# A two-layer graph network on one core: loads, mask and counts of the preparation moved

## The diff under test

The index loads go from the queue of SyncE to that of ScalarE. The two first tiles of x are loaded in the preparation; the scratch space of the preparation moves from their buffer `xg` to the mask's buffer `same`. VectorE and TensorE do the list work ahead of the weight work. The mask is spread in seven pieces: the first (three groups) in the preparation, six more in rounds 3 to 8 of SyncE. The inverse counts are made in rounds 120 to 125 in place of rounds 0 and 1. The bound of the indirect transfers is put into a register once per use of GpSimd.

```diff
-        spare = xg[:, :, :, :].rearrange("p s j f -> p (s j f)")
+        same = sb("same", [P, SLOTS], BF16)
+        spare = same[:, 5 * G:5 * G + 48 * F].bitcast(F32)
...
-        FIRST = 3
+        MASK = [(0, 3 * G), (3 * G, 5 * G)] + [(g * G, min(g + 4, EG) * G) for g in range(5, EG, 4)]
+        MASK_ROUND = 3
+        PRELOAD = 2
...
             @block.sync                                   # preparation, after the weight loads
-                sp.wait_ge(consts, 1)
-                sp.dma_start(dst_g[...], ...)             # 14 loads of src and dst
...
+                for n in range(PRELOAD):
+                    sp.dma_start(xg[:, n].rearrange("p j f -> p (j f)"), node_rows(A["x"], n)).then_inc(x_in[n], 16)
                 sp.wait_ge(same_ready, 1)
                 sp.dma_start(same_line, same_g[0:EG, :]).then_inc(same_lined, 16)
                 sp.wait_ge(same_lined, 16)
-                for part, (a, b) in enumerate(((0, FIRST * G), (FIRST * G, SLOTS))):
-                    sp.dma_start(same[:, a:b], line[:, a:b].to_broadcast([P, b - a])).then_inc(same_in[part], 16)
+                a, b = MASK[0]
+                sp.dma_start(same[:, a:b], line[:, a:b].to_broadcast([P, b - a])).then_inc(same_in[0], 16)
+            @block.scalar
+                act.wait_ge(consts, 1)
+                act.dma_start(dst_g[...], ...)            # the same 14 loads
...
             @block.tensor                                 # preparation
                 pe.wait_ge(consts, CONSTS)
+                pe.wait_ge(lists_ready, 1)                # the three list transposes, from the end to here
...
             @block.vector                                 # preparation
-                dve.wait_ge(weights_in, W_LOADS)
-                dve.wait_ge(consts, CONSTS)
                 V.memset(eps[:, :], LN_EPS)
...
+                dve.wait_ge(consts, CONSTS)
+                dve.wait_ge(groups_in, 16 * 8)
+                V.tensor_tensor(same_g, dst_g, prev_g, ALU.is_equal).then_inc(same_ready, 1)
...
+                dve.wait_ge(dst_in, 16 * 6)
+                V.tensor_copy(listed[0], src_l)           # the list work, moved ahead
...
+                dve.wait_ge(weights_in, W_LOADS)
                 dve.wait_ge(prep_v, 1)
                 V.tensor_scalar(u_wide[:, :], u_wide[:, :], u_col[:, 0:1], None, ALU.add)
...
+        COUNT = L1 - 3                                    # first phase, L1 is 123
...
-                    if S.kind(n) is not None:
+                    if S.kind(n) is not None and n >= PRELOAD:
...
+                    if 1 <= at.i - MASK_ROUND + 1 < len(MASK):
+                        a, b = MASK[at.i - MASK_ROUND + 1]
+                        sp.dma_start(same[:, a:b], line[:, a:b].to_broadcast([P, b - a])).then_inc(same_in[min(at.i - MASK_ROUND + 1, 2)], 16)
-                    if at.i == 9:
+                    if at.i == COUNT + 8:                 # SyncE stores the inverse counts
...
-                    if at.i == 0:
+                    if at.i == COUNT:                     # VectorE: starts of the targets' runs
...
-                    if at.i == 1:
+                    if at.i == COUNT + 2:
                         dve.wait_ge(ends_done, 1)
...
+                    if at.i == COUNT + 3:
                         link(V.tensor_scalar(span_g, span_g, -1.0, 1.0, ALU.mult, ALU.add))
-                        link(V.reciprocal(span_g, span_g))
+                        link(V.reciprocal(span_g[:, 0:G // 2], span_g[:, 0:G // 2]))
+                    if at.i == COUNT + 4:
+                        link(V.reciprocal(span_g[:, G // 2:G], span_g[:, G // 2:G]))
+                    if at.i == COUNT + 5:
                         by_place = span_g[0:EG]
...
+                last_row = pool.to_reg(N - 1)             # GpSimd, both phases (ROWS - 1 for tables)
...
-                                             bounds_check=N - 1, oob_is_err=False).then_inc(xd_in[e], 16)
+                                             bounds_check=last_row, oob_is_err=False).then_inc(xd_in[e], 16)
```

More of the change, by code:

```diff
@@ L187, in build @@
         out_idx = sb("out_idx", [P, EG, J], I32)
-        same = sb("same", [P, SLOTS], BF16)
         inv_count = sb("inv_count", [P, 3, G])
@@ L283, in build @@
         same_ready, same_lined = sem("same_ready"), sem("same_lined")
-        same_in = [sem(f"same_in{s}") for s in range(2)]
-        FIRST = 3
+        same_in = [sem(f"same_in{s}") for s in range(3)]
+        MASK = [(0, 3 * G), (3 * G, 5 * G)] + [(g * G, min(g + 4, EG) * G) for g in range(5, EG, 4)]
+        MASK_ROUND = 3
+        PRELOAD = 2
+        by_group, one_row = "(g n) -> g n", "(a n) -> a n"
+        line = same_line.rearrange("g n -> (g n)").rearrange(one_row, a=1)
+        x_in = [sem(f"x_in{s}") for s in range(6)]
         chain = sem("chain")
@@ L307, in _ @@
                     sp.dma_start(bias_wide[0:96, i, :], row.to_broadcast([96, F])).then_inc(weights_in, 16)
-                sp.wait_ge(consts, 1)
+                for n in range(PRELOAD):
+                    sp.dma_start(xg[:, n].rearrange("p j f -> p (j f)"), node_rows(A["x"], n)).then_inc(x_in[n], 16)
+                sp.wait_ge(same_ready, 1)
+                sp.dma_start(same_line, same_g[0:EG, :]).then_inc(same_lined, 16)
+                sp.wait_ge(same_lined, 16)
+                a, b = MASK[0]
@@ L310, in _ @@
+                sp.dma_start(same[:, a:b], line[:, a:b].to_broadcast([P, b - a])).then_inc(same_in[0], 16)
+            @block.scalar
+            def _(act):
+                act.wait_ge(consts, 1)
                 whole = (EG - 1) * G
                 size = E - whole
[L312 to L315, removed]
@@ L316, in _ @@
-                sp.dma_start(prev_g[0:1, 1:G], A["dst"][0:G - 1].rearrange(one_row, a=1)).then_inc(groups_in, 16)
-                sp.dma_start(prev_g[1:EG - 1, :], A["dst"][G - 1:whole - 1].rearrange(by_group, n=G)).then_inc(groups_in, 16)
-                sp.dma_start(prev_g[EG - 1:EG, 0:size], A["dst"][whole - 1:E - 1].rearrange(one_row, a=1)).then_inc(groups_in, 16)
+                act.dma_start(dst_g[0:EG - 1, :], A["dst"][0:whole].rearrange(by_group, n=G)).then_inc(groups_in, 16)
+                act.dma_start(dst_g[EG - 1:EG, 0:size], A["dst"][whole:E].rearrange(one_row, a=1)).then_inc(groups_in, 16)
@@ L319, in _ @@
+                act.dma_start(prev_g[0:1, 1:G], A["dst"][0:G - 1].rearrange(one_row, a=1)).then_inc(groups_in, 16)
+                act.dma_start(prev_g[1:EG - 1, :], A["dst"][G - 1:whole - 1].rearrange(by_group, n=G)).then_inc(groups_in, 16)
+                act.dma_start(prev_g[EG - 1:EG, 0:size], A["dst"][whole - 1:E - 1].rearrange(one_row, a=1)).then_inc(groups_in, 16)
                 many = (BLOCKS - 1) * P
-                sp.dma_start(block_now[0:BLOCKS - 1, :], A["dst"][0:many].rearrange(by_group, n=P)).then_inc(groups_in, 16)
@@ L321, in _ @@
-                sp.dma_start(block_now[BLOCKS - 1:BLOCKS, 0:BTAIL], A["dst"][many:E].rearrange(one_row, a=1)).then_inc(groups_in, 16)
-                sp.dma_start(block_prev[1:BLOCKS, :], A["dst"][0:many].rearrange(by_group, n=P)).then_inc(groups_in, 16)
+                act.dma_start(block_now[0:BLOCKS - 1, :], A["dst"][0:many].rearrange(by_group, n=P)).then_inc(groups_in, 16)
+                act.dma_start(block_now[BLOCKS - 1:BLOCKS, 0:BTAIL], A["dst"][many:E].rearrange(one_row, a=1)).then_inc(groups_in, 16)
@@ L323, in _ @@
+                act.dma_start(block_prev[1:BLOCKS, :], A["dst"][0:many].rearrange(by_group, n=P)).then_inc(groups_in, 16)
                 many = E // P * P
@@ L325, in _ @@
                     rest_of = E - many - first
[L326 to L332, removed]
-                for part, (a, b) in enumerate(((0, FIRST * G), (FIRST * G, SLOTS))):
-                    sp.dma_start(same[:, a:b], line[:, a:b].to_broadcast([P, b - a])).then_inc(same_in[part], 16)
+                    act.dma_start(sbuf[0:E // P, :], A[name][first:first + many].rearrange(by_group, n=P)).then_inc(dst_in, 16)
+                    act.dma_start(sbuf[E // P:E // P + 1, 0:rest_of], A[name][first + many:E].rearrange(one_row, a=1)).then_inc(dst_in, 16)
             W_LOADS = 16 * (6 + 4 + 5 + 2 + 2)
@@ L375, in _ @@
                 pe.wait_ge(consts, CONSTS)
+                pe.wait_ge(lists_ready, 1)
+                for k in range(3):
+                    mm = pe.transpose(bank[4][:, k * P:k * P + EG * J], listed[k], identity[0:EG * J, 0:EG * J])
+                mm.then_inc(lists_turned, 1)
                 pe.wait_ge(weights_in, W_LOADS)
@@ L387, in _ @@
                 pe.matmul(bank[3][:, F:2 * F], be_wide[:, 1, :], raw[:, 1, :], start=True, stop=True).then_inc(prep_p, 1)
[L388 to L391, removed]
             @block.vector
@@ L410, in _ @@
                 V.memset(ln_raw[:, :, :, :, :], 1.0)
+                dve.wait_ge(consts, CONSTS)
+                dve.wait_ge(groups_in, 16 * 8)
```

(43 more changed lines are left out.)

## The program it belongs to

```python
def layer_norm(x): ...                      # over the last axis, eps 1e-5

# block 1: a three-layer MLP on every node, with the sum of its edges' features
agg = segment_sum(edge_attr_128, dst, 50000)
h = concat([x, agg, broadcast(u)], 1)
h = layer_norm(relu(h @ W1 + b1)) * g1 + be1
h = layer_norm(relu(h @ W2 + b2)) * g2 + be2
x = layer_norm(x + h @ W3 + b3)

# block 2: two SAGE convolutions
def sage(x, Wl, bl, Wr):
    mean = segment_sum(x[src], dst) / max(count(dst), 1)
    out = mean @ Wl.T + bl + x @ Wr.T
    return out / max(norm(out), 1e-12)
h = relu(sage(x, W_l0, b_l0, W_r0))
h = relu(sage(h, W_l1, b_l1, W_r1))
out = layer_norm(x + h)
```

## Where the time went without the edit

| what | value |
|---|---|
| time, median of 3 runs | 1333.9 us (1331.41 to 1334.45) |
| the profiled execution's own time | 1334.77 us |
| its span in the profile | 1332.9 us |
| TensorE busy (PE) | 1166.3 us, 87% |
| VectorE busy (DVE) | 1029.9 us, 77% |
| ScalarE busy (ACT) | 1036.5 us, 78% |
| GpSimd busy (POOL) | 829.2 us, 62% |
| transfers (DMA) in 32 to 50 us | 306 GB/s, 86% of the DMA engines' time |
| transfers in 90 to 200 us | 145 GB/s, 45% |
| first phase starts, second phase starts | 31.4 us, 809.1 us |
| first and last scatter issued | 1193.65 us, 1321.19 us |

### Its profile

How to read it: one execution, slowest core, us unless ns; L and a number is a source line. 1 busy time by engine, 2 the same in 40 slices (tenths; PEclk the granted TensorE clock), 3 DMA queues, 4 the chain that set the end, 5 groups by cost and what they waited for, 6 DMA issues and landing times. The chain is left out here.

```text
span 1332.9 us, 36879 instructions
## 1 busy us (share of the span) xinstructions
PE 1166.3 (87%) x9261; PEld 1048.7 (79%) x9286; DVE 1029.9 (77%) x3186; ACT 1036.5 (78%) x4093; POOL 829.2 (62%) x847
## 2 busy tenths in 40 slices
PE   1499999999999999999999976999898898999900
PEld 1499999999999999999999975888776666688700
DVE  3499999999999999878877763888767777799910
ACT  0267877777887778999999995888789999988820
POOL 1457778777878775655555555667517775017775
PEclk9899999999999999999999997999999999999955
DMA  2424444444444433433444326888889999887510
GB/s 74 160 90 140 146 152 139 148 140 140 151 147 141 147 121 120 143 134 128 141 142 138 127 109 201 272 269 268 257 279 321 327 327 315 278 281 241 176 46 30
DMA packets 139093, 236.63 MB, mean 178 GB/s; under 512 B 20010, under 2 KB 34925, under 8 KB 138888
## 3 DMA queue, kind: packets, MB, share of 16 engines
q1 hardware_dynamic: 126216, 210.89, 47.4%
q0 software_dynamic: 12800, 24.85, 7.2%
HBM read 140.44 MB, written 96.54 MB: 178 GB/s over the span
## 5 line engine op out<-in xcount | busy, mean ns | idle before, releaser
L899 POOL TENSOR_TENSOR x<-v,ln_raw 128x512 f32<-128x512 f32 x123 | 128.9, 1048 | 175.2 <-DVE inv L799 168.1
L758 DVE BATCH_NORM_STATS2 ln_raw<-results 128x6 f32<-128x256 f32 x492 | 182.7, 419 | 5.4 <-ACT results L712 5.4
L1060 PE MATMUL bank<-wbuf,x1T 128*128 128x128 f32 x1184 | 182.8, 277 | 0.0
L1060 PEld LDWEIGHTS bank<-wbuf,x1T 128*128 128x128 f32 x1184 | 170.6, 194 | 7.7 <-issue 0.3
L907 POOL TENSOR_TENSOR xb<-xg,bias 128x512 f32<-128x512 f32 x123 | 161.5, 1313 | 6.0 <-PE bank L623 5.8
L1228 POOL DMA_INDIRECT out_dram<-results,out_idx x100 | 98.3, 983 | 102.3 <-ACT results L1107 72.5
L1094 ACT ACTIVATE junk<-bank 128x128 f32<-128x128 f32 x592 | 159.3, 305 | 0.0
L598 PE MATMUL bank<-wbuf,results 128*128 128x128 f32 x984 | 143.8, 277 | 0.0
L806 DVE SCALAR_TENSOR_TENSOR results<-bank,inv,bias 128x128 f32<-128x128 f32 x492 | 138.5, 344 | 5.7
L815 DVE SCALAR_TENSOR_TENSOR v<-bank,inv,xb 128x128 f32<-128x128 f32 x492 | 137.8, 343 | 5.2 <-PE bank L630 2.2
L598 PEld LDWEIGHTS bank<-wbuf,results 128*128 128x128 f32 x984 | 137.5, 194 | 4.6
(11 more groups left out here) (183 smaller groups left out, 3210.0 us busy)
## 6 DMA issues: line engine op xcount, KB each, us to landing
x_table<-x SPq DMA_DIRECT2D x122, 256.0 KB, 2.0
h_table<-results SPq DMA_DIRECT2D x122, 256.0 KB
rows<-h_table SPq DMA_DIRECT2D x122, 256.0 KB
xg<-x_table SPq DMA_DIRECT2D x122, 256.0 KB
xg<-in_x_dram SPq DMA_DIRECT2D x97, 256.0 KB, 2.6
out_dram<-x SPq DMA_DIRECT2D x97, 256.0 KB
inv_count<-inv_line SPq DMA_DIRECT2D x27, 256.0 KB, 3.9
rows<-x_table SPq DMA_DIRECT2D x25, 256.0 KB
```

The source lines that it names most:

```text
L758: ins = V.bn_stats(ln_raw[:, at.i % 2, layer, pair, :], row_pair(of, pair))
L899: Q.tensor_tensor(x1[:, n % 3], v3[:, n % 2], on_rows(ln_part(1 - at.i % 2, 1)[:, 2]), ALU.subtract).then_inc(x1_centred, 1)
L1060: mm = pe.matmul(zb[:, j * F:(j + 1) * F], x1T[:, n % 2, j * F:(j + 1) * F], wr, start=False, stop=j == J - 1 and k not in EDGES)
```

## A guess before measuring

The prediction took the first scan's place to carry through even rounds, and 100 GpSimd scatters to set the end. Its sum was 1333.9 - 16 (start) + 4 (counts) - 3 (register) = about 1319 us, range 1304 to 1328.

## Timing with the edit

The kernel needs nearly the same time, 0.26% less.

With the change the kernel takes 1330.03 us (median of 20 runs, 1325.73 to 1332.76) against 1333.13 us before (20 runs): a ratio of 0.9974, 95% interval 0.9966 to 0.9981. It is faster by 3.1 us in the medians and 3.5 us by the ratio, not by the 15 us of the forecast, and 1330 lies above the range of 1304 to 1328.

A forecast was written before the change was run, and what follows sets the result against it.

The forecast's parts named there:

- 16 us gained at the start: Kernel start: first scan of edge sums at about 42 us against 58.22, a gain of 16 us carried to the end.
- 4 us paid for the count work at the end of the first phase: Last rounds of the first phase: count chain of about 9.5 us, split over five rounds, partly hides; 4 us charged.
- 3 us from the register of the bound: The 100 scatters at the end: register loading may be part of 0.30 us issue each; up to 15 us, 3 counted.
- the preparation ends near 30 us: Kernel start: VectorE does list work, then 10.5 us of weight work, so preparation ends near 30 us, hardly earlier.
- The lists were to land at 17 to 20 us: Kernel start: index loads on ScalarE's queue bring the lists at 17 to 20 us instead of 28.45.
- free transfer time: Early rounds: the mask pieces moved there find free transfer time; no cost was charged.
- the rounds run evenly: From the first scan of edge sums on, rounds run evenly, so its place carries to the end; no loss charged.
- rival for a slower kernel: Lists still at 28.45, preparation ends near 41, 5 us gained; whole 9.5 us count chain paid: about 1338 us; slower 0.06.

## Looking back

### Why the forecast was wrong

The forecast was 1319 us from four terms: 16 us gained at the start, 4 us paid for the count work at the end of the first phase, 3 us from the register of the bound, and nothing elsewhere. Measured was 1330. The direction was right, but by luck: three sizes were wrong, two of them cancel, and the net gain comes from a place that the forecast did not look at.

**The main cause of the measured outcome.** The moved loads, mask and counts cancel: they give 8.1 us at the start and take 8.5 at the end of the first phase. What is left comes from the bound that sits in a register, which shortens the stretch of GpSimd's first 100 gathers in the second phase by 4.4 us (148.5 to 144.1). The register alone, in the kernel before, measured 0.9969 (0.9957 to 0.9980) of its time; the change with everything but the register measured 1.0011 (1.0001 to 1.0022); the whole change 0.9974. By these times the register is worth 4 to 5 us.

**The start: 16 us forecast, 8.1 found.** The forecast put the first scan of edge sums at 42 us, by a preparation that ends near 30 and 12 us after it; the scan came at 52.02, a gain of 6.2 us that was 8.1 by round 6. The step that failed is "the preparation ends near 30 us". Two things were wrong in it.
- The lists were to land at 17 to 20 us on the second queue; they landed at 24.61, against 28.45 before. Their 14 loads had 15.2 us of SyncE's queue (9.70 to 24.90) and took 18.3 us of ScalarE's (2.75 to 21.03); five of them held the queue for 2.17 to 3.70 us each (1.93 to 2.96 before), four of these of 0.3 KB. An earlier start by 7 us so came to 3.8 us at the landing. The Trainium skill ("DMA: Bandwidth & Descriptors", section "Issuing engines are not separate DMA queues") says that transfers from all queues share the same 16 DMA engines, and initiating transfers on several engines saves only the time to initiate them. The trace agrees as far as it goes: the loads began 7 us earlier and went no faster beside the weights. (The forecast also read all of 24.57 to 28.45 us as a wait for the lists; VectorE stood idle there for 1.69 us and worked on the mask for the rest.)
- The forecast saw that the weight work would run behind the lists, and took 10.5 us for it, but did not carry that through with a later landing. The preparation ended at 36.4 us, 5 later than before. With the weight work put first again, and everything else of the change kept, the first transpose came at 30.08 in place of 36.94 and the time fell to 1323.07 us. That order was a loss of about 7 us inside the change.

From the first transpose to the first scan it took 15.1 us where 12 were counted. The last gather for the first edge tile started at 41.95 and the tile's transposes at 48.44, 6.5 us later; the median from issue to landing of the 100 gathers of this phase is 3.6 us. The transfers' share was full in that stretch (busy time by window: length; TensorE's matmuls, its weight loads, VectorE, ScalarE, GpSimd; clock, DMA share, GB/s):

```profile
44.00:48.00 4.00, 2.41 (x12) 2.01 (x10) 0.00 (x0) 0.58 (x1) 3.51 (x4) 1.00 1.02 361
```

Three of the new mask pieces were issued between 38.3 and 41.7 us, so the forecast's "free transfer time" was not there. That the pieces held up the gathers is a reading of the trace; a later spread was not tried.

**The count work: 4 us forecast, 8.5 found.** The step that failed is the size. The forecast priced the chain at about 9.5 us and hid more than half. It left out the first part of the chain (2.8 us of four operations, which ran in idle time in the kernel before), so the whole is some 12 us. And only about a third of it hides: VectorE had about 8 of 40 us free in that stretch, but nearly all of that lay in one wait of 1.1 us a round for ScalarE, while the work came in five pieces of 1.7 to 3.9 us. The lines show the wait gone in the rounds with a piece, and each of the later four lengthens its round by its length less 0.7 to 1.2 us (a piece of 1.97 us by 0.82, one of 3.17 by 2.12). With the counts back in rounds 0 and 1 the last rounds took 66.12 us in place of 74.66; at the start this cost 2.14 us, because VectorE was idle there for 6.75 and 8.10 us. The kernel then took 1323.75 us.

**The register: 3 us forecast at the scatters, nothing found there, 4.4 us found at the gathers.** The forecast looked at the 100 scatters at the end, where 0.30 us of issue stands before each. The removed instruction is a MOVE of 29 ns, and the scatters kept their gap (0.98 + 0.31 us). The gain is at the gathers of the second phase, so that this term came near its size is luck. GpSimd paces the edge rounds there, copy and four gathers back to back, and in the kernel before a MOVE comes between the copy and the first gather (at 815.3 us, where the copy ends at 815.27 and the first gather starts at 816.06). That gap fell from 0.79 to 0.27 us in rounds that are written out, and from 0.87 to 0.81 in those of the loop. From the first copy to the last gather of the 25 groups it took 148.5 us in the kernel before and 144.1 in the changed one; of the four variants, the one with the number in each call took 148.5 and the three with the register 143.9 to 144.1.

The whole second phase differs by more in the profiles: 516.61 and 515.07 us in the two kernels with the number, 508.86 to 510.07 in the four with the register. Most of the rest is in the wait between these gathers and the next ones, 34.0 us before and 31.7 after. That wait was 32.8 with the number put back and 30.8 to 33.3 in the three variants with the register, so it is not shown to be the register's.

**Not forecast: 3.4 us lost in the edge rounds.** The forecast had the rounds run evenly, so that the place of the first scan carries to the end. In many turns of the loop three rounds take 18.79 us in place of 18.17. At one such place VectorE's comparison `steps` and GpSimd's addition start together. Before:

```profile
196.59 0.47 DVE L837 TENSOR_SCALAR steps<-src_row,pivot 128x512 bf16<-128x512 int32 x1
...
196.61 1.58 POOL L907 TENSOR_TENSOR xb<-xg,bias 128x512 f32<-128x512 f32 x1
```

After:

```profile
188.51 1.58 DVE L858 TENSOR_SCALAR steps<-src_row,pivot 128x512 bf16<-128x512 int32 x1
...
188.54 1.28 POOL L929 TENSOR_TENSOR xb<-xg,bias 128x512 f32<-128x512 f32 x1
```

(Both are timeline lines of VectorE and GpSimd.) One of the two is long by about what the other still had to run: before, GpSimd waits some 0.3 us; after, VectorE waits 1.1, and VectorE's delay reaches the round. The Trainium skill ("SBUF — State Buffer", section "Who interferes with whom") says that VectorE in its two-port modes and GpSimd contend for one pair of ports, which the first to issue holds for a whole instruction while the other blocks. The two pairs of lines agree with a lock; their starts, 20 and 30 ns apart, don't show who came first, and no line shows in which mode the comparison ran. Between rounds 18 and 72, such long turns came 2 times in the kernel before, 8 times in the changed one, and 4 to 7 times in the four variants, and in all six profiles a comparison of 1.57 us or more stands in each of these turns and in none of the others. No single part turns it on or off, and each count is from one execution, so what decides it stays open; the likeliest reading, not shown, is that any shift of some tens of ns does.

The forecast's rival for a slower kernel had most of the mechanism right: weight work behind the lists, so that the preparation ends late (41 us in the rival, 36.4 measured), and the count chain falling on the end of the first phase (9.5 us in the rival, 8.5 measured). The kernel came out faster only because of the second phase.

### What to carry to other kernels

Before work is moved off a start that looks slow, see which waits there are already hiding it: here the weight work sat in the wait for the lists and the counts in the wait for the first gathers, and both cost more where they went. In a software pipeline, free time that comes as a microsecond per round absorbs about that much of a longer piece of work, and the rest pushes the rounds behind it. When a change has several parts, time the smallest one alone: here the smallest, a bound kept in a register, carried the whole gain.

### What the runs showed of the hardware

- A register load of 29 ns on GpSimd's queue cost 0.52 us when it stood between a wait for GpSimd's own copy and an indirect transfer (a gap of 0.79 against 0.27 us), 0.06 us in the loop, and nothing between two indirect transfers (0.30 and 0.31 us).
- Four index loads of 0.3 KB held ScalarE's queue for 2.2 to 3.7 us each, and the same four SyncE's for 1.9 to 2.8 us in the kernel before; a load of 2 KB ahead of them took 0.27 us. Size alone doesn't decide it, as one load of 48.5 KB took 3.36 us and others of that size 0.3.
- A VectorE comparison of 128x512 took 0.48 us with GpSimd idle and 1.58 beside a GpSimd addition of 1.28 us; where the comparison kept its 0.47 us, the addition took 1.58.
